# Vector replicas made once in 32-partition groups and copied to the other three quarters by DMA

**Profiler page.** How to read it: one execution, slowest core, us unless ns; L and a number is a source line. 1 busy time by engine, 2 the same in 40 slices (tenths; PEclk the granted TensorE clock), 3 DMA queues, 4 the chain that set the end, 5 groups by cost and what they waited for, 6 DMA issues and landing times.

```text
span 3620.4 us, 54733 instructions
## 1 busy us (share of the span) xinstructions
PE 3305.7 (91%) x18424; PEld 1158.9 (32%) x18473; DVE 3270.9 (90%) x3237; ACT 958.5 (26%) x1875; POOL 2001.5 (55%) x1329
## 2 busy tenths in 40 slices
PE   5999999999999999999999999999999999996654
PEld 1323333333233233332332332323323323323554
DVE  3999999999999999999999989999999999996998
ACT  2222222222222222222222222222222222221666
POOL 4565666656656656566566566565665655643000
PEclk9999999999999999999999999999999999998777
DMA  4801101101101001011011010110110110102998
GB/s 157 275 18 17 21 17 19 19 17 21 20 14 24 18 17 21 17 19 19 17 23 19 15 22 18 18 20 17 19 19 17 23 18 15 23 10 84 344 343 302
DMA packets 110379, 193.37 MB, mean 53 GB/s; under 512 B 14864, under 2 KB 78224, under 8 KB 110224
## 3 DMA queue, kind: packets, MB, share of 16 engines
q1 hardware_dynamic: 56256, 112.70, 9.3%
q0 software_dynamic: 47040, 48.21, 8.2%
q10 hardware_dynamic: 7056, 32.12, 2.2%
HBM read 112.68 MB, written 80.28 MB: 53 GB/s over the span
## 4 chain that ended last, share of the span: by engine, by line
PE 65%; DVE 21%; issue 11%; DMA 1%; DVEq 1%; ACT 1%; SPq 0%; POOL 0%; ACTq 0%; POOLq 0%
PE banks L760 17%; PE banks L780 15%; PE banks L752 10%; DVE arena L646 5%; PE banks L738 5%; DVE arena L633 5%; PE banks L827 4%; PE banks L820 4%; DVE arena L683 3%; DVE arena L638 2%; PE banks L747 2%; PE banks L832 2%; PE banks L835 2%; PE banks L824 1%; DVE arena L628 1%
## 5 line engine op out<-in xcount | busy, mean ns | idle before, releaser
L646 DVE TENSOR_TENSOR arena<-banks,RX 128x3072 f32<-128x3072 f32 x392 | 1312.9, 3349 | 16.5 <-PE banks L753 10.6
L369 POOL TENSOR_TENSOR arena<-arena 128x1024 f32<-128x1024 f32 x196 | 465.2, 2374 | 739.2 <-DVE arena L638 739.2
L760 PE MATMUL banks<-arena,W 128*64 128x512 f32 x3136 | 864.9, 630 | 0.0
L780 PE MATMUL banks<-arena,sum 128*32 128x512 f32 x4704 | 761.0, 605 | 0.1
L638 DVE TENSOR_TENSOR arena<-banks,RX 128x1536 f32<-128x1536 f32 x392 | 686.7, 1752 | 23.8
L633 DVE TENSOR_TENSOR arena<-banks,RX 128x1024 f32<-128x1024 f32 x392 | 477.7, 1219 | 176.4 <-PE banks L738 176.2
L786 PE MATMUL banks<-arena,W 128*32 128x512 f32 x1176 | 559.7, 598 | 0.0
L628 DVE TENSOR_TENSOR arena<-banks,RX 128x1024 f32<-128x1024 f32 x392 | 476.1, 1215 | 56.8 <-PE banks L738 55.0
L752 PE MATMUL banks<-RX,WT 64*128 64x512 f32 x784 | 447.1, 651 | 78.8 <-DVE arena L633 78.8
L371 POOL TENSOR_TENSOR arena<-arena 128x1024 f32<-128x1024 f32 x196 | 463.8, 2366 | 15.4
L753 PE MATMUL banks<-XT,WT 64*128 64x512 f32 x784 | 447.2, 651 | 0.0
(11 more groups left out here) (79 smaller groups left out, 3386.4 us busy)
## 6 DMA issues: line engine op xcount, KB each, us to landing
acc<-zeros SPq DMA_DIRECT2D x49, 640.0 KB, 9.4
arena<-acc SPq DMA_DIRECT2D x49, 640.0 KB, 5.5
out_dram<-arena ACTq DMA_DIRECT2D x49, 640.0 KB, 5.8
arena<-xT_dram SPq DMA_DIRECT2D x49, 512.0 KB, 6.0
rows<-srcT_dram SPq DMA_DIRECT2D x49, 256.0 KB, 3.1
arena<-xQ_dram SPq DMA_DIRECT2D x49, 128.0 KB, 6.1
G<-x_dram,icur POOLq DMA_INDIRECT x196
XI<-x_dram,icur POOLq DMA_INDIRECT x196
```

The source lines that it names most:

```text
L369: pool.tensor_tensor(q, PB[:, g:g + 2, 0, :], PB[:, g:g + 2, 1, :], ALU.add).then_inc(q_half, 1)
L646: dve.tensor_tensor(ZZ[:, h, :, :].rearrange("p (n k) e -> p n k e", n=2), high[:, 0:2, 0:T].rearrange("p n (k e) -> p n k e", k=1) .to_br ...
L760: last = pe.matmul(acc0[64 * q:64 * q + 64, 0:T], W000[:, 4 * s + i, :], PA[:, s % 2, i, :], start=(s == 0 and half == 0), stop=False)
L780: last = pe.matmul(acc1[32 * k:32 * k + 32, 0:T], sum4[:, 28 - 4 * s:60 - 4 * s], ZZ[:, s % 2, 3 * n + k, :], start=(s == 0 and n == 0), s ...
```

**Timings so far.**

| What | Value |
|---|---|
| Time, median of 3 runs | 3621.48 us (3620.16 to 3623.47) |
| The profiled execution: time, span | 3622.37 us, 3620.4 us |
| Busy share of the span | PE 91%, DVE 90%, ACT 26%, POOL 55% |
| The chain that ended last | PE 65%, DVE 21%, issue 11%, DMA 1% |
| PE and DVE busy from 1000 to 2000 us | 960.39 us and 927.28 us |
| Starts of L628 for steps 2 to 7 of one tile and step 0 of the next | 1397.80, 1405.70, 1412.91, 1420.53, 1428.67, 1436.80, 1446.24 us |
| The three matmuls of L747, in three groups of 32 rows | 0.39 us from the first start to the last end |
| One matmul of L822 (`xr`), 128 columns, bf16 | starts at 1444.42 us, the next group of matmuls at 1444.74 us |
| One group of three f32 matmuls of L780, 32 columns each | a pass starts every 0.43 us; 12 records take 1.92 us |
| A group of four f32 matmul records of L760 | 1.08 us |
| Mean DMA rate over the span | 53 GB/s |

**Computes.**

```python
def _tp(x0, x1, y0, y1, w000, w011, w101, w110):
    out0 = (einsum('eu,ev,uvw->ew', x0, y0, w000) + INV_SQRT3 * einsum('euk,evk,uvw->ew', x1, y1, w110)) / sqrt(fan0)
    out1 = (einsum('eu,evk,uvw->ewk', x0, y1, w011) + einsum('euk,ev,uvw->ewk', x1, y0, w101)) / sqrt(fan1)
    return (out0, out1)
...
xj0, xj1 = _split(node_features[col])
m0, m1 = _tp(xj0, xj1, e0, e1, wm000, wm011, wm101, wm110)      # y of one channel
d0, d1 = _lin(xj0, xj1, lm0, lm1)
agg = segment_sum(_merge(m0 + d0, m1 + d1), row, N)
a0, a1 = _split(agg)
u0, u1 = _tp(x0, x1, a0, a1, wu000, wu011, wu101, wu110)        # y of 64 + 32 channels
ud0, ud1 = _lin(x0, x1, lu0, lu1)
return node_features + _merge(u0 + ud0, u1 + ud1)
...
x = _layernorm(x + layer(...), axis=-1)
```

**Modification.**

`xr0`, `xr1`, `xr2` become one piece `xr`, and `a1`, `a2`, `a3` one piece `a1`. In each, three matmuls with 32 output columns write three quarters of the partitions of `aux`, one for each component. ScalarE copies each quarter to partitions 0 to 31 of its slot in `RX` with an instruction of its own, and then issues three DMAs, each of which copies the three slots of those 32 partitions to another quarter. VectorE waits for these DMAs at step 0. The piece `xr` moves from step 7 to point 1 of step 4, where `a1` was; the joint `a1` stands at point 1 of step 5, where `a2` was; point 1 of step 6 and all of step 7 have no piece any more. The selection table has one matrix for the three `REPX` ones.

```diff
-          (4, 0): ["ud1"], (4, 1): ["a1"], (4, 2): ["ft1"],
-          (5, 0): ["ft2"], (5, 1): ["a2"], (5, 2): ["ft3"],
-          (6, 0): ["ft4"], (6, 1): ["a3"], (6, 2): ["a0"],
-          (7, 0): ["xr0"], (7, 1): ["xr1"], (7, 2): ["xr2"]}
+          (4, 0): ["ud1"], (4, 1): ["xr"], (4, 2): ["ft1"],
+          (5, 0): ["ft2"], (5, 1): ["a1"], (5, 2): ["ft3"],
+          (6, 0): ["ft4"], (6, 2): ["a0"]}
...
+            def evac_vector(first, other, pos, name):
+
+                act.wait_ge(aux_ready, pos.after(name))
+                for k in range(3):
+                    last = act.activation(RX[0:32, other, first + k, :], aux[32 * k:32 * k + 32, 0:T], copy)
+                last.then_inc(aux_evac, 1)
+
+            def replicate(first, other, pos, name, done):
+
+                act.wait_ge(aux_evac, pos.after(name))
+                for w in range(1, 4):
+                    act.dma_start(RX[32 * w:32 * w + 32, other, first:first + 3, :], RX[0:32, other, first:first + 3, :]
+                                  ).then_inc(done, 16)
+
...
-                elif name.startswith("xr"):
-                    evac(RX[:, other, 1 + n, :], pos, name, aux[:, 0:T])
-                elif name[0] == "a":
-                    evac(RX[:, other, 3 + n if n else 0, :], pos, name, aux[:, 0:T])
+                elif name == "xr":
+                    evac_vector(1, other, pos, name)
+                elif name == "a1":
+                    evac_vector(4, other, pos, name)
+                elif name == "a0":
+                    evac(RX[:, other, 0, :], pos, name, aux[:, 0:T])
...
+                        if front and (s, point) == (4, 2):
+                            replicate(1, 1 - par, pos, "xr", x1_in)
+                        if front and (s, point) == (5, 2):
+                            replicate(4, 1 - par, pos, "a1", a1_in)
...
+                    if s == 0:
+                        replicated("a1")
+                        dve.wait_ge(a1_in, t * 48 + 48)
                     dve.wait_ge(filled, op_after(t, s, 2))
...
                     if s == 0:
-                        replicated("xr2")
+                        dve.wait_ge(x1_in, t * 48 + 48)
                     dve.wait_ge(filled, op_after(t, s, 3))
...
-                elif name.startswith("xr"):
-                    last = pe.matmul(aux[:, 0:T], sel[:, REPX + n, :], ST[:, other, 2 + n, :], start=True, stop=True)
+                elif name == "xr":
+                    for k in range(3):
+                        q = slice(32 * k, 32 * k + 32)
+                        last = pe.matmul(aux[q, 0:T], sel[:, SELX, q], ST[:, other, 2 + k, :], start=True, stop=True)
...
-                elif name[0] == "a":
-                    last = pe.matmul(aux[:, 0:T], WM[:, n - 1, :], FT[:, n - 1, :], start=True, stop=True)
+                elif name == "a1":
+                    for k in range(3):
+                        last = pe.matmul(aux[32 * k:32 * k + 32, 0:T], WM[:, k, 0:F1], FT[:, k, :], start=True, stop=True)
```

More of the change, by code:

```diff
@@ L48, in selectors @@
     parts += [live & (r == 4 * n + m // 32) for n in range(2)]
-    parts += [live & (8 * ((tile - k) % 4) + r == m % 32) for k in range(3)]
+    parts += [live & (k < 3) & (8 * ((tile - k) % 4) + r == m % 32) for k in (m // 32,)]
     return np.concatenate([np.broadcast_to(a, (128, 128)) for a in parts], 1)
-SEL2, SEL4, REPX, NSEL = 0, 4, 6, 9
+SEL2, SEL4, SELX, NSEL = 0, 4, 6, 7
 def constants():
@@ L198, in build @@
         aux_ready, aux_evac = sem("aux_ready"), sem("aux_evac")
+        x1_in, a1_in = sem("x1_in"), sem("a1_in")
         filled, made = sem("filled"), sem("made")
@@ L481, in evac @@
                 act.activation(dst, ps, copy).then_inc(aux_evac, 1)
+            def evac_vector(first, other, pos, name):
[8 more added lines that the diff above has]
+                                  ).then_inc(done, 16)
             def piece(name, t, par, pos, first=False):
-                n = int(name[2:] or 0) if name[0] != "a" else int(name[1])
+                n = int(name[-1]) if name[-1].isdigit() else 0
                 other = 1 - par
@@ L536, in _ @@
                 piece(name, 0, 1, pro)
+                if name == "xr":
+                    replicate(1, 0, pro, "xr", x1_in)
+                if name == "a1":
+                    replicate(4, 0, pro, "a1", a1_in)
             body(0, 0, False, True)
```

**Forecast.** VectorE was taken to set the pace at 7.21 us a step, TensorE from step 4 on. Work of 1.8 us less and 0.9 us of stalls gave 43 us over 48 tiles, 3578 us; predicted 3575 us, range 3540 to 3610.

**Effect.** Change in run time: -1.8%.

| | Before | After |
|---|---|---|
| Median time | 3622.47 us (3620.16 to 3623.67) | 3556.36 us (3554.14 to 3560.93) |
| Ratio, 95% interval | | 0.982 (0.9803 to 0.9837) |
| Span of the profiled execution | 3620.4 us | 3559.1 us |
| PE, DVE busy | 91%, 90% | 89%, 92% |

The change gains 66.1 us by the medians, and 61.3 us between the two profiled executions, which the following accounts for.

A forecast was written before the change was run, and what follows sets the result against it.

The forecast's parts named there:

- TensorE, not VectorE, sets the length of steps 4 to 7: Steps 4 to 7 of a tile: TensorE sets the pace, since pieces push its 5.9 us a step beyond VectorE's 7.21 us.
- three 32-column matmuls run side by side: Joint pieces: matmuls overlap as those of L780 do; otherwise about 2 us more for a1, 0.6 us for xr.
- 1.8 us less TensorE work on the path: Each tile: a 1.06 us piece leaves step 6, and step 4's piece becomes the xr piece, 0.73 us less.
- stalls of 0.45 us each: After the xr and a1 pieces: TensorE waits while three copies hold the one bank, 0.9 us a tile.
- net 0.9 us a tile or 43 us: Steps 4 to 7: 1.8 us less work against 0.9 us of stalls, over 48 tiles, giving 3578 us.
- the xr pieces in step 7 count for nothing: Step 7: three xr matmuls leave, but TensorE is below 7.21 us there once its backlog is gone; nothing counted.
- the DMAs count for nothing: Replica DMAs: some 20 us before step 0 needs them, and ScalarE has time to issue them; no cost counted.

**Why the prediction was right, and where not.**

The main cause of the measured gain of 66 us is twofold. About 41 us come from a tile whose undisturbed length went from 65.63 to 64.78 us, as steps 4 to 7 are paced by TensorE. Undisturbed means without a fall of TensorE's clock, a stretch in which the granted clock is at the lower of its two levels, half speed. About 28 us come from these falls: there were 21 in 48 tiles before and 6 after. A stall of 10 us in tile 1 goes against it, and the first product starts 4 us earlier, for a reason that was not traced.

- **That TensorE, not VectorE, sets the length of steps 4 to 7: right.** They were 33.33 us together with VectorE's own pace at 7.20 us a step. With the three message pieces joined and the three xr pieces left in step 7 (called the message half below) they were 31.66 us.
- **That three 32-column matmuls run side by side: right.** Three took 0.39 us in bf16 and 1.03 us in f32, as long as one of 128 columns. The Trainium skill, "TensorEngine Tiling (Array Packing)", When to Use Tiling, lists it under column tiling: a stationary operand 32 columns wide allows four tiles side by side. The trace agrees with three.
- **1.8 us less TensorE work on the path, minus stalls of 0.45 us each, net 0.9 us a tile or 43 us: right in the net, with both terms too small.** The tile became 0.85 us shorter, 41 us over 48 tiles. The stalls are 0.55 and 0.57 us, larger than forecast, since three copies of 32 partitions take 1.79 us, 0.60 us each, and not 0.50 us as two other copies in succession suggested. With one copy of 96 partitions in place of the three (called single copies below), the steps lost 1.26 us a tile, and the undisturbed tile was 63.53 us, 2.10 us below the kernel before. So what left the path was worth 2.10 us and not 1.8 us, and the stalls cost 1.26 us and not 0.9 us. That the net came out within 0.05 us is partly luck, as the two misses cancel.
- **That the xr pieces in step 7 count for nothing: right.** With the three back in step 7 and the message half kept, step 7 was 8.38 us, as long as without them, and the tile was 0.83 us shorter than with the joint xr piece in step 4. By the undisturbed tiles the xr half of the change costs 40 us (48 × 0.83) and the message half gains 80 us (48 × 1.67). The time of the message half alone was only 5 us less than that of the whole change, 3551.6 us, for the falls of the clock took the rest.
- **That the DMAs count for nothing: wrong, once.** In a steady tile it holds: without them all steps were the same to 0.01 us. But they run beside the DMAs that fill the accumulator in HBM with zeros at the start, which keep the DMA engines busy until about 160 us. GpSimd's first scatter of results waits for the end of that fill, and step 6 of tile 1 became 10.4 us longer. Without the DMAs the kernel took 3545.5 us instead of 3556.4 us.
- **The sum left out the clock.** The granted clock of the kernel before, 0.99 as the mean from 1000 to 2000 us, looks full, yet it hides 21 falls to half speed over the tiles, each of which costs 1.60 us, 34 us in all. After the change 6 were left, with 5.9 us. This was in no step of the prediction, and moved the time from about 3584 us (what the other parts give) to 3556 us. The time lies in the range, but 19 us below the forecast for a reason that the forecast didn't have.

What the clock follows is shown in part. A delay of 0.73 us on VectorE in step 0, with TensorE's work untouched, brought the falls from 6 to 34 and the time from 3556.4 to 3626.6 us, where the delay itself is worth 35 us. Shorter tiles brought more of them too: 26 with the message half alone, whose undisturbed tile is 63.96 us, and 36 with the single copies and 63.53 us, where TensorE's work is that of the changed kernel (60.3 and 60.4 us busy in an undisturbed tile). So it is neither the amount of work nor the pieces that the change removed. Undisturbed tiles of 64.8 us had 6 and 4 falls (the change, and the change without DMAs). But they had 15, eight of them twice as long, where the same length was reached by the message half and a longer wait on VectorE.

With the falls counted in, a tile took on average, by the starts of step 0 from tile 3 to tile 47:

| Kernel | Undisturbed tile, us | Mean tile, us |
|---|---|---|
| before | 65.63 | 66.32 |
| the change and the delay on VectorE | 65.52 | 66.27 |
| the change | 64.8 | 64.86 |
| the change without the DMAs | 64.8 | 64.84 |
| the message half alone | 63.96 | 64.84 |
| the change with single copies | 63.53 | 64.71 |
| the message half and a delay on VectorE | 64.8 | 65.42 |

So what the steps gave below 64.8 us a tile, the falls took back almost whole. This is in the main why tiles shorter by 0.83 and by 1.26 us each made the kernel only 5 us faster. The last row shows that the undisturbed length alone doesn't give the mean.

The falls in steady tiles come where TensorE has just waited for VectorE. One such place is the turn of step 0 to 1, which every tile of every kernel has (2.02 us of work in 3.5 us where no delay was put in). The other is the turn of step 7 to 0 where step 7 has no piece (2.14 us in 3.5 us). Only some of these tiles are hit. The Trainium skill, "TensorE: Matmul & The Clock Gate", Part 1: The HAM clock gate, says that the gate follows how busy the engine has been lately, and that its sampling runs free of the program. By that rule it matters how a tile's pause falls against the sampling, and a new tile length shifts that from tile to tile. The regular pattern of hits in the kernel before (tiles 1, 3, 5, 8, 10, 12, 15, three in every seven) agrees, and so does the test with the delay. That rule itself was not tested apart from the tile lengths, and how many falls a given length brings can't be told ahead from these runs.

**What to carry to other kernels.**

In a loop of equal turns, take the length of an undisturbed turn from the starts of one instruction, and list apart the turns that are longer: a change of 0.85 us a turn, 41 us in all, came here with 28 us from the clock, and in two variants the clock took back what shorter steps had gained. The total can't tell the two apart. Before a small gain or loss is put down to an edit, look at the granted clock in stretches of a few microseconds, in both traces. And a merged piece also holds the shared buffer for longer: the three copies out of the one PSUM bank cost a wait of 0.55 us here, so the half of the change whose matmuls were not on the path, the xr piece, only made the tile longer.

**What the runs showed of the hardware that was not expected.**

- Falls of the clock recur in a pattern and hang on a detail of timing. Kernels whose TensorE work differs by less than 5% had between 4 and 36 of them. Their cost was 3 us with 4 falls (4 × 0.77) and some 58 us with 36 (36 × 1.60), in about 3600 us. Ahead of the fall of the kernel before that is shown, TensorE never waited longer than 1.07 us at a stretch.
- Three copies of 32 × 512 elements from three quarters of a PSUM bank take 1.79 us in succession, and one of 96 × 512 takes 0.59 us. In the kernel before, two copies of 128 × 512 from two banks (L506 and L507) start 0.50 us apart and last 0.60 and 0.59 us, while these start 0.60 us apart. The Trainium skill, "ScalarE: Activation LUTs", What ACT_TABLE_LOAD costs, says that copies in succession overlap by about 93 ns; the two copies from two banks agree, and the three copies from one bank don't.
- Issuing the three DMAs takes ScalarE's queue 1.80 us in a steady tile. Nine such DMAs, issued beside a saturated zero fill, were enough to delay the first scatter from 153.4 to 163.6 us.
